# Last attention's opening re-dealt over GpSimd, ScalarE's queue and the block boundary; outputs stored inside the last stage

## The chip, the cores and the metric

The kernel runs on all 8 cores of one Trainium2 chip. Each core takes 4 of the 32 sequences (256 tokens of 128 features each) through the whole network; no core talks to another. The metric is device time in microseconds, that of the slowest core. Before the change the median is 765.88 us (2 runs, 764.51 and 767.24).

## The reference, cut to what matters

Twelve residual stages in a row, each `x = x + [0.5 *] f(layernorm(x))`: two feed-forward stages around each of four attentions. The change touches the opening of the last attention (with the end of the two feed-forward stages ahead of it) and the very end.

```python
    x = x + 0.5 * _L2_ffn_ref(_layernorm(x, axis=-1), ...)     # 16 experts, top 2
    x = x + 0.5 * _L3_ffn_ref(_layernorm(x, axis=-1), ...)
    x = x + _L3_attn_ref(_layernorm(x, axis=-1), ...)
    x = x + 0.5 * _L3_ffn_ref(_layernorm(x, axis=-1), ...)

def _L3_attn_ref(x, w_qkv, b_qkv, w_out, b_out):               # 16 heads of 8 features
        q, k, v = jnp.split(x @ w_qkv + b_qkv, 3, axis=-1)     # then to heads
        q = jax.nn.elu(q) + 1
        k = jax.nn.elu(k) + 1
        rot_q = apply_rope(q)
        rot_k = apply_rope(k)
        attn_num = jnp.einsum('bhid,bhjd->bhij', rot_q, rot_k)
        attn_denom = jnp.einsum('bhid,bhjd->bhij', q, k)
        attn_weights = attn_num / attn_denom
        out = jnp.einsum('bhij,bhjd->bhid', attn_weights, v)
        return out.transpose(0, 2, 1, 3).reshape(B, N, D) @ w_out + b_out
```

So each sequence needs two score products per head, one of the plain features (denominators) and one of the rotated ones (numerators), and the inverse of every denominator.

## The kernel before, in words

The order of the work is written out by hand. A stage is a function with one or two blocks; in a block each of the five engines (TensorE `tensor`, VectorE `vector`, ScalarE `scalar`, GpSimd `gpsimd`, SyncE `sync`) runs its own program in order, and semaphores tie them together. A block ends only when all five have ended theirs, and the next begins then. Between stages semaphores are cleared as well (line 185).

**The last attention, `att3`.** It has two blocks.

The **first block** finishes the expert stage before it and the whole first pass of the feed-forward stage `ffn3`, as 24 items (numbers 0 to 23; a gate and an up product, a tanh on ScalarE at L2146, two VectorE operations at L2054 and L2056, a down product at L2188). In their gaps it prepares sequences 0 and 1 of the attention. For sequence 0:

- `features` (L1912) adds the two halves of elu+1 into `feat`, queries and keys side by side. `times_cosine` (L1916), `swap` (TensorE, L1994), `turn_swapped` (VectorE, L1939) and `rotate` (L1921) make the rotated features `rot`.
- The products run in bf16, and their precision comes from cutting each number in three bf16 parts. Kind 0 is `feat`, kind 1 is `rot`. `round_first` (ScalarE, L1976) gives part 0, `cut_rest` (L1927) what is left, `round_second` (ScalarE, L1980) part 1, `cut_last` (L1932) part 2. In the first block kind 0 is cut by VectorE, kind 1 by GpSimd.
- `write` (L2026) sends the parts of one kind to memory, and `read` (L2040, L2042) fetches them back as the 72 rows that the products want, three DMAs for queries and three for keys per kind and half of the heads. All are on SyncE's queue, in the order write kind 0, read kind 0 half 0, write kind 1, read kind 1 half 0. The second halves are read at the start of the second block.
- TensorE ends the block with the denominators of the first two of the 8 pairs of heads (L2009), and with the swap of sequence 1.

The expert stage's last result is added by `add_half` (L2061), and VectorE and GpSimd then normalise it for the last feed-forward half: `norm_stats` (L333 to L343), `norm_pool` (GpSimd, L370), `norm_apply` (L355), a transpose on TensorE (L408) and `plain_in` (ScalarE, L1984), for which items 21 to 23 wait.

The **second block** is the attention proper, one turn per sequence and in it one step per pair of heads. ScalarE inverts the denominators as exp(-ln d) (L2378, L2382; one table load, L2403, ahead of the first). VectorE makes the error of the inverse (L2276, L2273) and numerator times inverse (L2287, L2284); GpSimd corrects three of four heads (L2327), VectorE the fourth (L2291). TensorE makes numerators and denominators (L2009) and the weighted values (L2430, L2433). The preparing of sequence t+2 runs in the gaps of turn t.

**The end.** The last stage `ffn3` adds two half results of 512 tokens to `x_all` (L1123). Then a block of its own stores `x_all` with two DMAs of 256 KB (L198, L199) and waits for both.

## Time and profile before

| | us |
|---|---|
| median of the runs | 765.88 |
| the profiled execution | 768.85 |
| its span, first to last instruction, slowest core (core 5) | 766.2 |
| busy on that core: PE / DVE / ACT / POOL | 650.5 / 464.0 / 312.7 / 215.7 |

All times of the trace are counted from the start of core 5's span. In the trace the first block of `att3` ends at about 614.5 us, and its second block ends at about 740 us. PE is TensorE, DVE VectorE, ACT ScalarE, POOL GpSimd, and SPq the queue of SyncE, on which a DMA's row shows its issue, not its transfer.

### The profile page before, as it was taken

What the parts mean: (1) busy time and instruction counts of PE and PEld (TensorE: products, weight loads), DVE (VectorE), ACT (ScalarE), POOL (GpSimd) and SP (SyncE); (2) the same over time, 40 slices, a digit from 0 to 9 for tenths busy, and PEclk for the clock granted to TensorE, in tenths of its full rate; (3) what the DMA queues carried; (4) which work ended last, traced back from release to release, by engine and by line L of the source; (5) the groups of instructions that cost most, each with busy time, mean ns of one, the idle gap of its engine ahead of it and who ended that gap; (6) DMA issues with size and microseconds to landing.
All of it is one profiled execution on the core that took longest, in us unless ns stands there. A gap on an engine that the chain in (4) does not pass through costs nothing. (4 is left out here: it accounts for less than half of the span.)

```text
span 766.2 us, 16500 instructions; the slowest of 8 cores (757.6 to 766.2 us)
## 1 busy us (share of the span) xinstructions
PE 650.5 (85%) x6744; PEld 445.4 (58%) x6744; DVE 464.0 (61%) x1089; ACT 312.7 (41%) x652; POOL 215.7 (28%) x192
## 2 busy tenths in 40 slices
PE   3899999876899898988877998679897759889887
PEld 2676777666477776766864556545454425445445
DVE  5776666648243535453476763557654478898964
ACT  1366656433345353523002232313233267567631
POOL 2223070001010202011001331113422458788640
PEclk9899999878999999999878999969998859999997
DMA  7600000010000000000000000000000233333101
GB/s 213 213 2 3 1 3 2 1 42 2 1 3 1 4 1 3 2 3 2 2 1 0 1 1 0 1 0 1 0 1 0 80 107 114 92 121 101 51 2 27
DMA packets 16235, 23.07 MB, mean 30 GB/s; under 512 B 1776, under 2 KB 12400, under 8 KB 16032
## 3 DMA queue, kind: packets, MB, share of 16 engines
q1 hardware_dynamic: 15104, 21.50, 9.3%
q8 instruction: 53, 0.87, 0.4%
q10 hardware_dynamic: 1056, 0.52, 0.3%
q14 instruction: 22, 0.18, 0.1%
HBM read 18.35 MB, written 3.67 MB: 29 GB/s over the span
## 5 line engine op out<-in xcount | busy, mean ns | idle before, releaser
L2327 POOL TENSOR_TENSOR att_w_fix<-att_miss,att_w 128x512 f32<-128x512 f32 x48 | 65.8, 1384 | 29.5 <-DVE att_w L2284 29.5
L1610 ACT ACTIVATE att_prob<-bank,att_low 128x256 f32<-128x256 f32 x128 | 50.2, 476 | 14.9 <-DVE att_low L1460 12.1
L2009 PE MATMUL bank<-att_q_rows,att_k_rows 72*128 72x256 bf16 x256 | 39.4, 286 | 18.2 <-DVE att_miss L2273 8.5
L1460 DVE TENSOR_REDUCE att_low<-bank 128x4 f32<-128x1024 f32 x32 | 39.1, 1223 | 23.9 <-PE bank L1701 23.9
L2604 POOL TENSOR_TENSOR att_moved<-att_masked,att_low 128x408 f32<-128x408 f32 x16 | 13.9, 868 | 140.7 <-DVE att_low L2555 140.7
L2430 PE MATMUL bank<-att_w,att_v 128*32 128x256 f32 x256 | 47.4, 409 | 2.1 <-POOL att_w_fix L2327 1.3
L2009 PEld LDWEIGHTS bank<-att_q_rows,att_k_rows 72*128 72x128 bf16 x256 | 22.2, 100 | 40.4 <-issue 12.7
L1695 PE MATMUL bank<-att_k,att_q_heads 64*64 64x256 f32 x512 | 40.2, 389 | 1.4 <-DVE att_q_steps L1418 0.8
L2433 PE MATMUL bank<-att_w_fix,att_v 128*32 128x256 f32 x192 | 41.1, 394 | 0.0
L878 PE MATMUL bank<-wt,ffn_xT 128*128 128x128 f32 x256 | 37.2, 314 | 3.3 <-PEq L185 3.3
L2378 ACT ACTIVATE att_inv<-bank 128x512 f32<-128x512 f32 x64 | 34.8, 599 | 11.9 <-PE bank L2009 11.9
L2738 PE MATMUL bank<-mix,prob_spread 128*102 128x128 f32 x256 | 32.3, 280 | 7.9 <-DVE prob_spread L2575 7.9
L878 PEld LDWEIGHTS bank<-wt,ffn_xT 128*128 128x128 f32 x256 | 36.2, 229 | 3.8 <-issue 3.8
L2146 ACT ACTIVATE att_th<-bank 128x512 f32<-128x512 f32 x24 | 14.3, 597 | 56.6 <-PE bank L2213 56.6
L2547 DVE COPY att_v<-bank 102x512 f32<-102x512 f32 x16 | 11.1, 691 | 43.5 <-PE bank L2715 43.5
L2382 ACT ACTIVATE att_inv<-att_inv 128x512 f32<-128x512 f32 x64 | 37.0, 638 | 0.0
L1715 PE MATMUL bank<-const,att_prob 128*128 128x128 f32 x256 | 36.0, 284 | 1.0 <-DVE att_probT L1454 1.0
L2658 ACT COPY att_mixed<-bank 102x512 f32<-102x512 f32 x32 | 18.8, 586 | 40.0 <-PE bank L2738 36.4
L2054 DVE SCALAR_TENSOR_TENSOR att_hid<-att_th,bank 128x512 f32<-128x512 f32 x24 | 16.4, 684 | 30.7 <-ACT att_th L2146 30.6
L2738 PEld LDWEIGHTS bank<-mix,prob_spread 128*102 128x102 f32 x256 | 29.6, 171 | 9.2 <-DVE prob_spread L2575 8.7
L2727 PE MATMUL bank<-att_k,q_spread 128*32 128x51 f32 x2048 | 29.5, 210 | 4.9 <-DVE att_masked L2552 2.7
L2273 DVE SCALAR_TENSOR_TENSOR att_miss<-bank,att_inv 128x512 f32<-128x512 f32 x48 | 31.3, 678 | 3.5 <-ACT att_inv L2382 3.5
(409 smaller groups left out, 1516.8 us busy)
## 6 DMA issues: line engine op xcount, KB each, us to landing
att_q_rows<-parts_dram SPq DMA_DIRECT2D x48, 96.0 KB
att_k_rows<-parts_dram SPq DMA_DIRECT2D x48, 96.0 KB
parts_dram<-att_parts SPq DMA_DIRECT2D x8, 384.0 KB, 3.3
wqkv<-in_L_attn_w_qkv_dram SPq DMA_DIRECT2D x1, 1536.0 KB, 9.7
const<-in_const_dram SPq DMA_DIRECT2D x1, 588.0 KB, 3.8
wd<-in_L_ffn_Wd_dram SPq DMA_DIRECT2D x1, 576.0 KB, 8.0
ffn_raw_int<-in_ffn_w_dram SPq DMA_DIRECT2D x1, 576.0 KB, 4.8
x_all<-in_L_attn_x_dram ACTq DMA_DIRECT2D x2, 256.0 KB, 5.0
```

The source lines that it names most:

```text
L878: last = pe.matmul(y_b[n % BANKS][:, k * P:(k + 1) * P], xT[:, t, k * P:(k + 1) * P], g["wt"][:, WE1 + e, :], start=True, stop=True)
L1460: dve.tensor_reduce(low[:, u % 2, :], unit_b[u % 2].rearrange("p half two c -> p (half two) c"), AX.X, ALU.max, negate=True).then_inc(low_ ...
L1610: last = act.activation(prob[:, u % 2, two, half, :], unit_b[u % 2][:, half, two, :], ACT.Exp, bias=low[:, u % 2, 2 * half + two:2 * half ...
L1695: pe.matmul(unit_b[u % 2][cols, half, two, :], q_heads[rows, t % 2, 4 * u + 2 * two + m, :, :].rearrange("p h i -> p (h i)"), k[rows, t % ...
L1715: last = pe.transpose(flip_b[two][:, (2 * j + half) * P:(2 * j + half + 1) * P], prob[:, u % 2, two, half, j * P:(j + 1) * P], c("ident"))
L2009: last = pe.matmul(banks[e][:, j * S:(j + 1) * S], k_rows[:, kind, 2 * p + e, j * P:(j + 1) * P], q_rows[:, kind, 2 * p + e, :], start=Tru ...
L2327: pool.tensor_tensor(flat(w_fix[:, place % 4]), miss[:, n % 4, :], flat(w[:, n % 6]), ALU.mult).then_inc(w_pool.sem, 1)
L2378: act.activation(inv[:, n % 4, :], den_b[n % DEN][:, :], ACT.Ln).then_inc(logged.sem, 1)
L2382: act.activation(inv[:, n % 4, :], inv[:, n % 4, :], ACT.Exp, scale=-1.0).then_inc(inverted.sem, 1)
L2430: last = pe.matmul(o_b[32 * grp:32 * grp + 32, 0:S], v[:, t % 2, j, at:at + 32], w[:, (2 * n + e) % 6, j, :], start=(m == 0 and j == 0), s ...
L2433: last = pe.matmul(o_b[32 * grp:32 * grp + 32, 0:S], v[:, t % 2, j, at:at + 32], w_fix[:, by_pool(2 * n + e) % 4, j, :], start=False, stop ...
L2738: last = pe.matmul(mix_b[half][0:BK, (u % 4) * P:(u % 4 + 1) * P], prob[:, u * BK:(u + 1) * BK], g["mix"][:, :, :].rearrange("p g i -> p ( ...
```

## The change

- **First queries and keys, kind 0.** `cut_rest` and `cut_last` of sequence 0 go from VectorE's program to GpSimd's, right after `times_cosine`, ahead of `norm_pool`; ScalarE's `round_second` for them moves ahead of `linear(1)`.
- **Kind 1.** ScalarE's `round_first` moves ahead of `plain_in`. The write of kind 1 is issued by ScalarE, after its `round_second`, and no longer by SyncE.
- **Reads.** The read of kind 0, second half, moves from the start of the second block to SyncE's end of the first.
- **Inverses.** The table load and the inverses of pair 0 move into the first block, at the end of ScalarE's program.
- **Order at the block's end.** TensorE swaps sequence 1 ahead of the last down product and the denominators; the denominators of pair 0 come ahead of the last down product. VectorE does `turn_swapped(1)` ahead of the last `add_half`.
- **Stores.** The block at the very end goes; SyncE stores each half of `x_all` inside the last stage's block as soon as it is added.

```diff
@@ network
+                elif n == STAGES[-1]:
+                    ffn3(nc, g, NB, names[n], True, (out_dram, stored))
                 else:
                     stages[n](nc, g, NB, names[n], True)
-        with nc.Block() as block:
-            @block.sync
-            def _(sp):
-                xv = x_all[:, :].rearrange("p (t d) -> p t d", d=P)
-                half = NB
-                sp.dma_start(out_dram[:, 0:half, :], xv[:, 0:half, :]).then_inc(stored.sem, 16)
-                sp.dma_start(out_dram[:, half:, :], xv[:, half:, :]).then_inc(stored.sem, 16)
-                sp.wait_ge(stored.sem, 32)
@@ ffn3
+            @block.sync
+            def _(sp):
+                out_dram, stored = store_to
+                for t in range(turns):
+
+                    sp.wait_ge(added.sem, added.at(t + 1, 1))
+                    sp.dma_start(out_dram[:, t * N:(t + 1) * N, :], x_tiles(g, t, N)).then_inc(stored.sem, 16)
+                sp.wait_ge(stored.sem, 16 * turns)
@@ att3, a helper (its lines stood in the second block's turn)
+        def inverses(act, t, p):
+            act.wait_ge(den_ps.sem, den_ps.at(t, p + 1))
+            for e in range(2):
+                n = t * HEADS + 2 * p + e
+
+                if n >= 4:
+                    act.wait_ge(roughed.sem, n - 3)
+                act.activation(inv[:, n % 4, :], den_b[n % DEN][:, :], ACT.Ln).then_inc(logged.sem, 1)
+            for e in range(2):
+                n = t * HEADS + 2 * p + e
+                act.wait_ge(logged.sem, n + 1)
+                act.activation(inv[:, n % 4, :], inv[:, n % 4, :], ACT.Exp, scale=-1.0).then_inc(inverted.sem, 1)
@@ att3, first block, vector
                         norm_apply(dve, g, norms[3], None, 1)
-                        cut_rest(dve, 0, 0)
-                        cut_last(dve, 0, 0)
...
                 ch.end()
+                turn_swapped(dve, 1)
                 add_half(1, LAST_Q1, o_b)
-                turn_swapped(dve, 1)
@@ gpsimd
                 times_cosine(pool, 0)
+                cut_rest(pool, 0, 0)
+                cut_last(pool, 0, 0)
                 norm_pool(pool, g, norms[3], None)
                 rotate(pool, 0)
                 cut_rest(pool, 0, 1)
-                pool.wait_ge(split.sem, split.at(0, 1))
                 cut_last(pool, 0, 1)
@@ sync
                 write(sp, 0, 0)
                 read(sp, 0, 0, 0)
-                write(sp, 0, 1)
                 read(sp, 0, 1, 0)
+                read(sp, 0, 0, 1)
@@ scalar
                         round_first(act, 0, 0)
+                        round_second(act, 0, 0)
                         linear(act, 1)
                         exponentials(act, 1)
-                        round_second(act, 0, 0)
+                        round_first(act, 0, 1)
                         plain_in(act, 1)
-                        round_first(act, 0, 1)
                         round_second(act, 0, 1)
+
+                        write(act, 0, 1)
                 round_first(act, 1, 0)
+                act.add_instruction(mybir.InstLoadActFuncSet(name=nc.get_next_instruction_name(), act_func_set_id=6))
+                inverses(act, 0, 0)
@@ tensor
                 down(len(items) - 2)
-                down(len(items) - 1)
+                pe.wait_ge(s["v_ready"].sem, 1)
+                swap(pe, 1)
                 pe.wait_ge(gated.sem, len(items))
                 denominators(pe, 0, 0)
+                down(len(items) - 1)
                 denominators(pe, 0, 1)
-                pe.wait_ge(s["v_ready"].sem, 1)
-                swap(pe, 1)
@@ second block, sync, scalar
-                for kind in range(2):
-                    read(sp, 0, kind, 1)
+                read(sp, 0, 1, 1)
...
-                        act.wait_ge(den_ps.sem, den_ps.at(t, p + 1))
...
+                        if t * PAIRS + p >= 1:
+                            inverses(act, t, p)
...
-                act.add_instruction(mybir.InstLoadActFuncSet(name=nc.get_next_instruction_name(), act_func_set_id=6))
                 each_turn(act, NB, turn)
```

ScalarE from the first rounding of kind 0 to the last three tanh of the first block, before and then changed (a CAST from `feat` or `rot` is `round_first`, one from `left` `round_second`, the COPY `plain_in`):

```order
L1976 CAST att_10_parts<-att_10_feat 128x2x256
L1961 ACTIVATE att_10_lin<-bank,col 128x256
L1962 ACTIVATE att_10_neg<-bank,col 128x256
L1961 ACTIVATE att_10_lin<-bank,col 128x256
L1962 ACTIVATE att_10_neg<-bank,col 128x256
L1967 ACTIVATE att_10_neg<-att_10_neg 128x512
L1980 CAST att_10_parts<-att_10_left 128x2x256
L1984 COPY ffn_xT<-bank 128x512
L1976 CAST att_10_parts<-att_10_rot 128x2x256
L1980 CAST att_10_parts<-att_10_left 128x2x256
L2146 ACTIVATE att_10_th<-bank 128x512 x3
```
```order
L1979 CAST att_10_parts<-att_10_feat 128x2x256
L1983 CAST att_10_parts<-att_10_left 128x2x256
L1964 ACTIVATE att_10_lin<-bank,col 128x256
L1965 ACTIVATE att_10_neg<-bank,col 128x256
L1964 ACTIVATE att_10_lin<-bank,col 128x256
L1965 ACTIVATE att_10_neg<-bank,col 128x256
L1970 ACTIVATE att_10_neg<-att_10_neg 128x512
L1979 CAST att_10_parts<-att_10_rot 128x2x256
L2000 COPY ffn_xT<-bank 128x512
L1983 CAST att_10_parts<-att_10_left 128x2x256
L2042 DMA parts_dram<-att_10_parts 128x6x256
L2161 ACTIVATE att_10_th<-bank 128x512 x3
```

Both roundings moved up by one piece of other work, and a DMA now stands in ScalarE's order between the last rounding and the tanh of item 21.

GpSimd in the same stretch, before and then changed (`left` is written by `cut_rest`, `parts` by `cut_last`):

```order
L1916 TENSOR_TENSOR att_10_part<-att_10_feat,const 128x512
L370 TENSOR_TENSOR att_10_norm_rstd<-att_10_norm_var,power 128x4
L1921 TENSOR_TENSOR att_10_rot<-att_10_rot,att_10_part 128x512
L1927 TENSOR_TENSOR att_10_left<-att_10_rot,att_10_parts 128x512
L1932 TENSOR_TENSOR att_10_parts<-att_10_left,att_10_parts 128x2x256
```
```order
L1919 TENSOR_TENSOR att_10_part<-att_10_feat,const 128x512
L1930 TENSOR_TENSOR att_10_left<-att_10_feat,att_10_parts 128x512
L1935 TENSOR_TENSOR att_10_parts<-att_10_left,att_10_parts 128x2x256
L364 TENSOR_TENSOR att_10_norm_rstd<-att_10_norm_var,power 128x4
L1924 TENSOR_TENSOR att_10_rot<-att_10_rot,att_10_part 128x512
L1930 TENSOR_TENSOR att_10_left<-att_10_rot,att_10_parts 128x512
L1935 TENSOR_TENSOR att_10_parts<-att_10_left,att_10_parts 128x2x256
```

Two operations now stand between `times_cosine` and the normaliser's `norm_pool`.

ScalarE at the boundary of the two blocks (the branches), before and then changed:

```order
L1976 CAST att_10_parts<-att_10_feat 128x2x256
L2045 UNCONDITIONAL_BRANCH
L2364 UNCONDITIONAL_BRANCH
L2403 ACT_TABLE_LOAD
L2378 ACTIVATE att_10_inv<-bank 128x512 x2
L2382 ACTIVATE att_10_inv<-att_10_inv 128x512 x2
L1980 CAST att_10_parts<-att_10_left 128x2x256
```
```order
L1979 CAST att_10_parts<-att_10_feat 128x2x256
L2190 ACT_TABLE_LOAD
L1992 ACTIVATE att_10_inv<-bank 128x512 x2
L1996 ACTIVATE att_10_inv<-att_10_inv 128x512 x2
L2061 UNCONDITIONAL_BRANCH
L2382 UNCONDITIONAL_BRANCH
L1983 CAST att_10_parts<-att_10_left 128x2x256
```

The table load and the four operations of the first pair now stand ahead of the boundary.

## Rows read from the trace of the kernel before

**Rows 1.** Spans: core, us from first to last instruction, mean granted TensorE clock.
```profile
core 5: 766.2 us, clock 0.918
```

**Rows 2.** Windows: length, PE, PEld, DVE, ACT, POOL busy; PE clock, DMA share, GB/s.
```profile
617.20:630.00 12.80, 8.79 (x33) 3.52 (x34) 11.85 (x24) 7.91 (x17) 7.23 (x7) 0.50 0.39 121
```

**Rows 3.** Timeline, first block: start us, us, engine line operation, tiles, count [idle before].
```profile
587.86 0.68 DVE L1912 TENSOR_TENSOR att_feat<-att_lin,att_neg 128x512 f32<-128x512 f32 x1
588.57 0.62 ACT L1976 CAST att_parts<-att_feat 128x512 bf16<-128x512 f32 x1 [2.08 <-DVE att_feat L1912]
588.62 1.27 POOL L1916 TENSOR_TENSOR att_part<-att_feat,const 128x512 f32<-128x512 f32 x1 [3.96 <-DVE att_feat L1912]
...
591.67 0.48 ACT L1961 ACTIVATE att_lin<-bank,col 128x256 f32<-128x256 f32 x1 [2.48 <-PE bank L1989]
...
592.28 0.17 DVE L335 TENSOR_TENSOR att_norm_apart<-att_norm_stats 128x4 f32<-128x4 f32 x1
...
592.90 0.16 DVE L343 SCALAR_TENSOR_TENSOR att_norm_var<-att_norm_mv 128x4 f32<-128x4 f32 x1
593.14 1.01 POOL L370 TENSOR_TENSOR att_norm_rstd<-att_norm_var,power 128x4 f32<-128x4 f32 x1 [3.25 <-DVE att_norm_var L343]
...
594.11 1.26 POOL L1921 TENSOR_TENSOR att_rot<-att_rot,att_part 128x512 f32<-128x512 f32 x1
594.18 2.13 DVE L355 SCALAR_TENSOR_TENSOR xn<-x_all,att_norm_mean,att_norm_rstd 128x128 f32<-128x128 f32 x4 [1.12 <-POOL att_norm_rstd L370]
...
595.67 1.17 PE L408 MATMUL bank<-const,xn 128*128 128x128 f32 x4 [4.04 <-DVE xn L355]
596.23 0.68 DVE L1927 TENSOR_TENSOR att_left<-att_feat,att_parts 128x512 f32<-128x512 f32 x1
...
597.47 0.58 ACT L1984 COPY ffn_xT<-bank 128x512 f32<-128x512 f32 x1
...
598.31 0.40 SPq L2026 DMA_DIRECT2D parts_dram<-att_parts  x1
...
600.59 1.15 POOL L1932 TENSOR_TENSOR att_parts<-att_left,att_parts 128x512 bf16<-128x512 f32 x1 [0.79 <-ACT att_parts L1980]
...
601.98 0.60 ACT L2146 ACTIVATE att_th<-bank 128x512 f32<-128x512 f32 x1 [1.53 <-PE bank L2213]
```

**Rows 4.** Timeline, SyncE's queue and the start of the second block.
```profile
601.65 0.80 SPq L2040 DMA_DIRECT2D att_q_rows<-parts_dram  x1
...
606.00 1.29 SPq L2026 DMA_DIRECT2D parts_dram<-att_parts  x1
...
610.35 0.67 SPq L2040 DMA_DIRECT2D att_q_rows<-parts_dram  x1
...
613.85 0.65 SPq L2042 DMA_DIRECT2D att_k_rows<-parts_dram  x1
...
615.12 1.28 ACT L2403 ACT_TABLE_LOAD   x1 [7.49 <-PEq L2045]
...
617.17 1.03 PE L2009 MATMUL bank<-att_q_rows,att_k_rows 72*128 72x256 bf16 x4 [5.66 <-DMA att_k_rows<-parts_dram]
...
618.05 0.69 DVE L2276 TENSOR_TENSOR att_miss<-bank,att_inv 128x512 f32<-128x512 f32 x1 [5.81 <-ACT att_inv L2382]
...
619.25 0.68 DVE L2287 TENSOR_TENSOR att_w<-bank,att_inv 128x512 f32<-128x512 f32 x1
```

**Rows 5.** Timeline, second block: a small VectorE operation beside one of GpSimd.
```profile
620.61 1.65 POOL L2327 TENSOR_TENSOR att_w_fix<-att_miss,att_w 128x512 f32<-128x512 f32 x1 [6.96 <-DVE att_w L2284]
...
621.56 0.72 DVE L335 TENSOR_TENSOR att_apart<-att_stats 128x2 f32<-128x2 f32 x1
```

**Rows 6.** Timeline, the end of the program.
```profile
760.88 0.69 DVE L1123 TENSOR_TENSOR x_all<-bank,x_all 128x512 f32<-128x512 f32 x1 [1.45 <-PE bank L1166]
...
762.74 0.50 SPq L199 DMA_DIRECT2D out_dram<-x_all  x1
```

**Rows 7.** Timeline, SyncE's queue near the start: the longest single DMA issue.
```profile
14.95 6.81 SPq L1534 DMA_DIRECT2D wg<-in_L_ffn_Wg_dram  x1
```

More of the change, by code:

```diff
@@ L1080, in _, with ffn3 @@
                 down(LAST1)
-def ffn3(nc, g, NB, pre, handed):
+def ffn3(nc, g, NB, pre, handed, store_to):
     N, NH = 4, 3
@@ L2371, in turn @@
                     for p in range(PAIRS):
-                        act.wait_ge(den_ps.sem, den_ps.at(t, p + 1))
-                        for e in range(2):
-                            n = t * HEADS + 2 * p + e
-                            if n >= 4:
-                                act.wait_ge(roughed.sem, n - 3)
-                            act.activation(inv[:, n % 4, :], den_b[n % DEN][:, :], ACT.Ln).then_inc(logged.sem, 1)
-                        for e in range(2):
-                            n = t * HEADS + 2 * p + e
-                            act.wait_ge(logged.sem, n + 1)
-                            act.activation(inv[:, n % 4, :], inv[:, n % 4, :], ACT.Exp, scale=-1.0).then_inc(inverted.sem, 1)
+                        if t * PAIRS + p >= 1:
+                            inverses(act, t, p)
                         if p == 2 and t >= 1:
```

## The prediction

> **What bounds the kernel now.** I read the spans of the cores first: core 5 is the slowest, 766.2 us [rows 1]. The chain of waits followed back from the end covers only the last stage, so I read the opening of the last attention in the timeline, engine by engine, and then asked in the windows what limits the stretch behind it. The reader is to see three delays one behind the other.
>
> The first is in VectorE's order. Kind 0 of sequence 0 is ready at 587.86 + 0.68 = 588.54 and its first part is rounded from 588.57 to 589.19, but VectorE cuts the rest only at 596.23, since a whole normalisation stands in between in its program; so SyncE writes the parts out at 598.31 [rows 3]. The second is in SyncE's order. GpSimd has cut kind 1 by 600.59 + 1.15 = 601.74 [rows 3], but its write stands behind six reads of kind 0 and is issued at 606.00, 4.26 us late; its reads go out from 610.35 to 613.85 + 0.65 = 614.50 [rows 4]. The third is the boundary of the blocks, which waits for that last read: ScalarE had been idle for 7.49 us when its table load began at 615.12, and VectorE's first work of the second block, which needs the inverses, starts at 618.05; TensorE's numerators, released by the last keys, run at 617.17 [rows 4].
>
> From there VectorE sets the pace: 11.85 of 12.80 us busy between 617.2 and 630, while TensorE has 8.79 us of work in it at a mean granted clock of 0.50, its lower level of 1.2 GHz [rows 2]. So how much earlier VectorE starts is what the opening is worth.
>
> **The change, part by part.**
>
> *Cuts of kind 0 on GpSimd.* GpSimd is free at 588.62 + 1.27 = 589.89 and idle until 593.14 [rows 3]. cut_rest there costs 1.15 (the operation of that size at 600.59), round_second on ScalarE 0.62 (as at 588.57), cut_last 1.15 [rows 3]; with 0.05 for each hand-over that is 591.05, 591.72, 592.92, and the write goes at 592.97, 5.34 us sooner. ScalarE's linear(1) waits for TensorE until 591.67 anyway [rows 3], so the moved rounding costs it 0.05. The Trainium skill (GPSIMD Engine Reference, Engine selection) sends element-wise work with two inputs to VectorE, GpSimd being about half as fast; the rows have 1.15 against 0.68, so by that rule this is a loss of 0.94 us for the two cuts. By the rows the place in the order is worth more than that.
>
> *What the cuts hold up.* VectorE's small operations of the normalisation begin at 592.28, inside the new cut_last (591.77 to 592.92). The nearest row for such a meeting is in the second block: a VectorE subtraction with both inputs in SBUF took 0.72 instead of 0.17 us and ended at 622.28 as GpSimd's operation ended at 622.26 [rows 3, 5]. So I charge 0.6 us (592.92 less 592.33): variance, reciprocal root, rotate and the normalised rows all come 0.6 later than in [rows 3]. If nothing meets it is 0; if the cuts too are stretched to the 1.65 of [rows 5] it is 1.6. I take 0.6, since the meeting lasts that long by the rows. The Trainium skill (SBUF — State Buffer, SBUF: two separate sides) says that GpSimd and a VectorE operation with two SBUF inputs take one port pair in turn, each holding it for a whole instruction; the trace's 0.72 agrees.
>
> *Kind 1.* rotate ends at 594.11 + 1.26 + 0.6 = 595.97. round_first follows at once: 596.62; cut_rest 597.82. plain_in waits for the transposes, 595.67 + 1.17 + 0.6 = 597.44, and runs at 597.47 as it did [rows 3], so item 21 starts when it did. round_second comes behind it, 598.05 to 598.67, cut_last ends at 599.87, and ScalarE issues the write at 599.92 instead of 606.00: 6.08 us sooner. An issue took 0.40 to 1.29 [rows 3, 4], so ScalarE is free by 601.21 and the tanh of item 21, due at 601.98 [rows 3], is covered by 0.77 us. Without that cover every tanh behind it would be late by the excess.
>
> *Landing and reads.* A write lands 3.34 us after its issue with nothing else under way (598.31 to 601.65) and 4.35 us with six reads under way (606.00 to 610.35) [rows 3, 4]. The new one overlaps six reads (596.31 to about 600.7): I take 4.35, so 604.27. SyncE then issues twelve reads, not six: six took 4.15 (610.35 to 614.50), so twelve take 8.3 and end at 612.6. The last keys of kind 1 land within 617.17 - 613.85 = 3.32 us of their issue [rows 4], by 611.1. SyncE is now the last engine of the block. The inverses follow denominators that stood at 609.6 before and come no later now; table load, two logarithms and two exponentials took 615.12 to 618.05, 2.93 us, of which the load of 1.28 now precedes the denominators [rows 4]: done by about 611.8. The swap, the last down product and turn_swapped only change places, and end by about 611.
>
> *The boundary.* 614.50 to 615.12 was 0.62 [rows 4], so the second block begins at about 613.2 and VectorE at 613.3 instead of 618.05: 4.75 us sooner. The first product with the inverse came 1.20 after that (619.25) [rows 4]; the numerators, 1.03 long from 613.3, are ready for it.
>
> *The six reads moved ahead of the boundary* cost it 4.15 us on SyncE; without them the boundary would fall with ScalarE's 611.8. They are needed only by the fifth pair, so nothing gains from them. Reads of kind 1's second half move up with the block.
>
> *Stores.* Before, the last sum ends at 761.57, the second store goes at 762.74 and the span ends at 766.2, 3.46 us after [rows 1, 6]. Now that store goes at 761.6, which alone gives 1.2 us; but the clearing of semaphores, part of the 1.17 us between 761.57 and 762.74, now follows the store. Its cost lies between nothing and 0.8; I take half, so the gain is 0.8 us, between 0.4 and 1.2. The first store lies beside the second half of the stage.
>
> **Sum.** 4.75 + 0.8 = 5.55 us. The profiled execution took 768.85 us, 2.65 above its span; 768.85 - 5.55 = 763.3. It stood 2.97 above the median of 765.88, and against the median that is **760.3 us**, 0.7% less. With the port meeting at 0 and the landing at 3.34 the opening gives 6.35, with 1.2 at the end 7.55: 758.3. With the cuts at 1.65 it gives 3.75, with 0.4 at the end 4.15: 761.7. The two runs lie 1.4 either side of their median, so this case alone spans 757 to 763.
>
> **Rivals.**
>
> *SyncE becomes the bound (20%).* The write on another queue may not overtake the six reads but wait for them: 4.36 us of reads and then 3.34 give 607.6, twelve reads end at 615.95, the block at 616.6, and VectorE starts 1.45 sooner; with the end 2.25 in all, **763.6 us**. For it: twelve reads in a row on a queue whose six held up a write by 4.26. Against: the write at 606.00 came right behind six reads and landed in 4.35. The Trainium skill (DMA: Bandwidth & Descriptors, Issuing engines are not separate DMA queues) says that transfers of all queues run on the same 16 engines and interleave, and that a second issuing engine saves only issue time; in this trace that issue time was 4.26 us of reads ahead.
>
> *The gain is given back inside the attention (10%).* Only the stores count: 0.8, **765.1 us**. For it: GpSimd and TensorE have waits of their own later. Against: VectorE's 11.85 of 12.80 [rows 2] leaves no slack to swallow an earlier start.
>
> *ScalarE is held by its DMA (5%).* A DMA issue can hold an engine: one took 6.81 us early on [rows 7]. Held so, ScalarE is free at 606.73 instead of by 601.98, the tanh of items 21 to 23 are 4.75 late, the write lands at 610.07 to 611.1, twelve reads end at 618.4 to 619.4, and VectorE starts at 619.1 to 620.1, later than 618.05; less 0.8 at the end that is 0.3 to 1.3 us slower, **766.2 to 767.2 us**. It decides from an issue of about 5.6 to 6.6 us on. Against: with six reads ahead the issue took 1.29 [rows 4].
>
> That the change does less than it says is excluded by the order of instructions, which shows every move.
>
> **How the numbers follow.** The forecast has 62%, the rivals 20, 10 and 5; 3% are left for what I don't see. 760.3 is the likeliest case's. The range, 756.8 to 764.6, holds that case whole and the first rival, and leaves out the other two. A measurement tells about 2% from no change, that is 15.3 us; no case comes near it on either side, so within 2% has 0.97, faster 0.02, slower 0.01.
>
> **What would show it.** GpSimd's cut_rest near 589.9 in this count; a write of kind 0 about 5 us sooner; ScalarE's DMA before the tanh of item 21, and that tanh not later; VectorE's normalisation about 0.6 later behind cut_last; SyncE's last read as the last event before the boundary; numerators with no wait for keys; VectorE about 4.75 us nearer to item 21 than before; the second store right behind the last sum. It would be wrong if ScalarE's DMA row were several us long, if the numerators still waited for keys, if VectorE showed new waits between the fifth and eighth pair, or if the span did not shrink by what the boundary moved.

## The result, and the profile after

The changed kernel takes 762.76 us (median of 15 runs) against 767.31 us (14 runs) for the kernel before: a ratio of 0.9939, 95% interval 0.9919 to 0.9958, or some 4.7 us less; the medians count every run, while the ratio leaves out the three runs of 15 and two of 14 in which some cores ran at a lower granted clock. I had forecast 760.3 us and 5.55 us less. The forecast stood against a median of two runs, 765.88; the many runs put that base 1.43 us higher, and the gain came out about 1 us smaller. That small difference hides a larger one: two terms were worth more than I reckoned, and about 2 us were given back at a place that I had taken for fixed. That the number still came close is luck, as errors of opposite sign cancelled.

The profiled execution takes 762.89 us, its slowest core spans 761.1. The view of the cores (us from the first to the last instruction, mean granted TensorE clock), to be set beside [rows 1]:

```profile
core 1: 753.0 us, clock 0.933
...
core 3: 760.9 us, clock 0.923
...
core 6: 761.1 us, clock 0.925
```

**The opening**, core 6, from the timelines of GpSimd, VectorE, SyncE's queue and ScalarE (start, length, engine, line, what, idle before). The features start at 587.30:

```profile
589.29 1.17 POOL L1930 TENSOR_TENSOR att_left<-att_feat,att_parts 128x512 f32<-128x512 f32 x1
591.19 1.15 POOL L1935 TENSOR_TENSOR att_parts<-att_left,att_parts 128x512 bf16<-128x512 f32 x1 [0.73 <-ACT att_parts L1983]
591.73 0.63 DVE L329 TENSOR_TENSOR att_norm_apart<-att_norm_stats 128x4 f32<-128x4 f32 x1
592.37 0.40 SPq L2042 DMA_DIRECT2D parts_dram<-att_parts  x1
597.98 1.15 POOL L1935 TENSOR_TENSOR att_parts<-att_left,att_parts 128x512 bf16<-128x512 f32 x1 [0.74 <-ACT att_parts L1983]
599.16 0.38 ACTq L2042 DMA_DIRECT2D parts_dram<-att_parts  x1
601.31 0.60 ACT L2161 ACTIVATE att_th<-bank 128x512 f32<-128x512 f32 x1 [3.42 <-PE bank L2232]
603.24 0.65 SPq L2056 DMA_DIRECT2D att_q_rows<-parts_dram  x1
609.99 1.15 ACT L1996 ACTIVATE att_inv<-att_inv 128x512 f32<-128x512 f32 x2
610.90 0.65 SPq L2058 DMA_DIRECT2D att_k_rows<-parts_dram  x1
612.31 0.65 SPq L2056 DMA_DIRECT2D att_q_rows<-parts_dram  x1
612.35 0.69 DVE L2295 TENSOR_TENSOR att_miss<-bank,att_inv 128x512 f32<-128x512 f32 x1 [1.74 <-PEq L2061]
```

Kind 0 is cut on GpSimd and written at 592.37; kind 1 is written by ScalarE at 599.16, without holding the tanh at 601.31, which waits for TensorE. The twelve reads end at 611.55, behind the inverses at 611.14, and VectorE's first product with the inverse starts at 612.35: 25.05 us after the features instead of 618.05 - 587.86 = 30.19 [rows 3, 4].

**The end**, same core, timelines of VectorE and SyncE's queue; the store now stands right behind the last sum, and the span ends 3.21 us after that sum instead of 4.63 [rows 1, 6]:

```profile
757.20 0.69 DVE L1117 TENSOR_TENSOR x_all<-bank,x_all 128x512 f32<-128x512 f32 x1 [1.25 <-PE bank L1169]
...
757.92 0.38 SPq L1135 DMA_DIRECT2D out_dram<-x_all  x1
```

**In between** something was lost. I cut each core's timeline at four instructions of VectorE: the features, the first product with the inverse, the last sum of the attention (128x256), the last sum of all. Slowest core before (5) and after (6), in us:

| piece | before | after | saved |
|---|---|---|---|
| start of the features | 587.86 | 587.30 | 0.56 |
| opening: features to first product with the inverse | 30.19 | 25.05 | 5.14 |
| second block: to the last sum of the attention | 122.09 | 124.30 | -2.21 |
| last stage: to the end of the last sum | 21.43 | 21.24 | 0.19 |
| tail: to the end of the span | 4.63 | 3.21 | 1.42 |
| span | 766.2 | 761.1 | 5.1 |

The first row is not the change's doing: it lies ahead of all that was moved, and the features start anywhere from 580.3 to 587.9 us by core before and from 580.9 to 587.3 after. Averaged over the eight cores, the savings of the five pieces are 0.10, 4.98, -1.39, -0.50 and 1.32, together 4.5: the last stage gives something back too, which the slowest core hides, since its last stage was already long before.

Over all cores the second block took 121.75 to 122.43 before; after, five of eight took 124.13 to 124.34, two 122.7, and core 1 took 121.51. The last stage took 21.24 on six cores; before, 21.24 to 21.43 on three and 19.80 on five. The instructions of the second block are the same but for the moved reads and inverses, so the cores of one run can be set side by side. Windows of core 6 at 36, 42, 78 and 124 us after its first product (length, busy TensorE, weight loads, VectorE, ScalarE, GpSimd; granted clock, DMA share, GB/s):

```profile
648.35:654.35 6.00, 4.09 (x18) 1.83 (x19) 6.00 (x10) 1.35 (x4) 5.29 (x5) 0.67 0.30 87
654.35:660.35 6.00, 5.48 (x33) 3.07 (x31) 4.60 (x9) 4.39 (x10) 3.50 (x3) 0.76 0.21 57
690.35:696.35 6.00, 5.33 (x28) 2.41 (x25) 5.17 (x9) 3.23 (x7) 4.15 (x3) 0.72 0.55 166
736.35:742.35 6.00, 4.26 (x9) 1.91 (x8) 2.40 (x12) 1.88 (x2) 1.02 (x1) 0.74 0.01 3
```

The same windows of core 1, whose second block took 121.51:

```profile
643.07:649.07 6.00, 3.82 (x18) 1.74 (x19) 6.00 (x10) 1.35 (x4) 5.53 (x5) 0.72 0.32 98
649.07:655.07 6.00, 5.48 (x41) 3.44 (x40) 5.92 (x11) 4.98 (x10) 4.63 (x4) 1.00 0.16 45
685.07:691.07 6.00, 6.00 (x48) 3.31 (x46) 6.00 (x11) 4.12 (x9) 4.79 (x5) 1.00 0.44 149
```

In the windows at 42 and 78 us core 6 runs at a granted clock of 0.76 and 0.72 where core 1 runs at 1.00, and there its VectorE does 4.60 and 5.17 us of work where core 1's does 5.92 and 6.00. At 42 us both have TensorE busy for 5.48 us, but core 6 gets through 33 products in it and core 1 through 41. ScalarE's logarithms date the steps. Core 6, then core 1:

```profile
654.55 1.07 ACT L1992 ACTIVATE att_inv<-bank 128x512 f32<-128x512 f32 x2
655.51 1.15 ACT L1996 ACTIVATE att_inv<-att_inv 128x512 f32<-128x512 f32 x2
658.27 0.37 ACT L1958 COPY att_xT<-bank 128x256 f32<-128x256 f32 x1 [1.61 <-PE bank L374]
658.54 1.09 ACT L1992 ACTIVATE att_inv<-bank 128x512 f32<-128x512 f32 x2
...
691.13 1.10 ACT L1992 ACTIVATE att_inv<-bank 128x512 f32<-128x512 f32 x2
692.08 1.18 ACT L1996 ACTIVATE att_inv<-att_inv 128x512 f32<-128x512 f32 x2
696.03 1.09 ACT L1992 ACTIVATE att_inv<-bank 128x512 f32<-128x512 f32 x2 [2.77 <-PE bank L2025]
```

```profile
649.54 1.08 ACT L1992 ACTIVATE att_inv<-bank 128x512 f32<-128x512 f32 x2
650.50 1.15 ACT L1996 ACTIVATE att_inv<-att_inv 128x512 f32<-128x512 f32 x2
651.84 0.37 ACT L1958 COPY att_xT<-bank 128x256 f32<-128x256 f32 x1 [0.19 <-PE bank L374]
652.11 1.09 ACT L1992 ACTIVATE att_inv<-bank 128x512 f32<-128x512 f32 x2
...
684.67 1.10 ACT L1992 ACTIVATE att_inv<-bank 128x512 f32<-128x512 f32 x2
685.63 1.18 ACT L1996 ACTIVATE att_inv<-att_inv 128x512 f32<-128x512 f32 x2
687.96 1.09 ACT L1992 ACTIVATE att_inv<-bank 128x512 f32<-128x512 f32 x2 [1.15 <-PE bank L2025]
```

One step takes 658.54 - 654.55 = 3.99 us on core 6 and 2.57 on core 1, a later one 4.90 and 3.29: 3 us together, and each time ScalarE waits longer for TensorE, which is at its lower level there. From the first of these logarithms in the block to the last, all the other steps agree on the two cores to within 0.3 us, all but one of them to within 0.04. So the theory with which I went to the experiments: the opening and the stores gave 6.6 us on the slowest core, and falls of TensorE's clock inside the second block took 2.2 back. The rivals: the stores carry all of it; ScalarE's queue carries the opening; the new order of reads and cuts itself lengthens the second block, and the clock only follows.

### The profile page after: what moved, and what is told of

Same layout as the page of the kernel before. It is cut to its first block and busy times, and to the rows that moved or that the text cites. A ratio compares the mean times of both kernels' runs of the same rounds, so it can differ in the third digit from the quotient of the medians.

```text
span 761.1 us, 16488 instructions; the slowest of 8 cores (752.2 to 761.1 us)
## 1 busy us (share of the span) xinstructions
PE 648.6 (85%) x6744; PEld 443.0 (58%) x6744; DVE 463.2 (61%) x1087; ACT 312.6 (41%) x652; POOL 218.0 (29%) x194
## 5 line engine op out<-in xcount | busy, mean ns | idle before, releaser
L872 PE MATMUL bank<-wt,ffn_xT 128*128 128x128 f32 x256 | 34.8, 300 | 3.3 <-PEq L185 3.3
L872 PEld LDWEIGHTS bank<-wt,ffn_xT 128*128 128x128 f32 x256 | 33.7, 216 | 3.7 <-issue 3.7
```

Source lines behind the costliest of these rows:

```text
L872: last = pe.matmul(y_b[n % BANKS][:, k * P:(k + 1) * P], xT[:, t, k * P:(k + 1) * P], g["wt"][:, WE1 + e, :], start=True, stop=True)
```

## The experiments

### The stores by themselves, and everything but the stores

The kernel before with the stores moved; and the changed kernel with them back in a block of their own.

```diff
 # stores alone (against the kernel before), and the reverse against the changed one
+                elif n == STAGES[-1]:
+                    ffn3(nc, g, NB, names[n], True, (out_dram, stored))
...
-        with nc.Block() as block:
-            @block.sync
-            def _(sp):
...
```

> The kernel before with only the stores moved into the last stage. If the stores' gain is what the traces of before and after differ by at the end, the tail from the end of the last sum to the end of the span falls from 4.33 to 4.86 us to 3.2, the opening and the second block of the last attention stay at 30 and 122 us, and the time falls by 1.3 us against before (ratio 0.998). If I had sized it right in the prediction, the tail falls by 0.8. If the clearing of semaphores behind the store costs as much as the earlier store gains, the tail stays at 4.4.

Measured: 764.41 us, ratio 0.9977 (0.9959 to 0.9995). The tail is 3.20 to 3.28 us on every core, 4.50 in the median before: 1.3 us, not the 0.8 of the prediction.

> The changed kernel with the stores left in a block of their own at the end, so the opening's part of the change alone. My theory: the first product with the inverse comes 25 to 25.6 us after the features instead of 29.6 to 30.7, the second block gives 2 us of that back in most cores (124.2 instead of 122.1), the tail is 4.3 to 4.9 us, and the time is 1.3 us above the changed kernel's, 3.3 us below before's (ratio 0.9955). Rival: the stores carry the whole of the measured difference; then the time is before's.

Measured: 764.27 us, ratio 0.9967 (0.9945 to 0.9990); opening 25.23 to 25.93, tail 4.4. The stores do not carry all of it. But my expectation missed in one point: only one core has a second block of 124.18, the others 122.3 to 122.7, with an opening only half a microsecond longer. A fixed cost of the new order would not do that.

### The opening, piece by piece

The write of kind 1 back on SyncE:

```diff
                 read(sp, 0, 0, 0)
+                write(sp, 0, 1)
                 read(sp, 0, 1, 0)
...
-                        write(act, 0, 1)
```

> The changed kernel with the write of kind 1 put back on SyncE, behind its six reads of kind 0, instead of on ScalarE. My theory: now that kind 0 is written 5 us sooner, the six reads end at about 599.3 in the changed trace's count (595.16 plus 4.15), when the cuts of kind 1 end at 599.13; so the write goes out only about 0.2 us later, and the second block begins within 0.3 us of the changed kernel's, at 25.0 to 25.9 us after the features. Rival: ScalarE's queue is worth the several us that the write had stood behind the reads (4.26 before); then the block begins 4 us later, at 29.

Measured: 763.31 us, ratio 0.9957 (0.9937 to 0.9976); opening 24.99 in the median, 25.13 in the changed kernel. With kind 0 cut early, ScalarE's queue is worth nothing. Core 1, timelines of GpSimd and of SyncE's queue:

```profile
593.91 1.15 POOL L1935 TENSOR_TENSOR att_parts<-att_left,att_parts 128x512 bf16<-128x512 f32 x1 [0.74 <-ACT att_parts L1983]
...
594.74 0.65 SPq L2058 DMA_DIRECT2D att_k_rows<-parts_dram  x1
595.43 0.55 SPq L2042 DMA_DIRECT2D parts_dram<-att_parts  x1
```

The cut ends at 595.06, the six reads at 595.39, the write goes at 595.43: once kind 0 is written early, its reads are out of the way.

The cuts of kind 0 back on VectorE:

```diff
                         norm_apply(dve, g, norms[3], None, 1)
+                        cut_rest(dve, 0, 0)
+                        cut_last(dve, 0, 0)
...
                 times_cosine(pool, 0)
-                cut_rest(pool, 0, 0)
-                cut_last(pool, 0, 0)
...
+                pool.wait_ge(split.sem, split.at(0, 1))
                 cut_last(pool, 0, 1)
```

ScalarE's second rounding goes back behind the exponentials with them, and its copy of the transposed rows ahead of the first rounding of kind 1.

> The changed kernel with the two cuts of kind 0 back on VectorE behind the normalisation, and ScalarE's second rounding back behind the exponentials. My theory: kind 0 is written at about the old place (10.4 us after the features, 5.4 later than now), but kind 1's cuts come only 2 us later than now and its write no longer waits behind reads; SyncE's twelve reads start with kind 0 some 5 us later, and the block then begins about 3 us later than the changed kernel's, at 28 us after the features. Rival 1: the cuts do not matter while kind 1's write is on ScalarE's queue; then 25. Rival 2: they carry the whole gain; then 30.

Measured: 762.59 us, ratio 0.9953 (0.9935 to 0.9972). The opening is 26.98 in the median, 1.85 us longer than in the changed kernel (I had expected 3), yet the time is the same: the second block is 121.75 to 122.12 on all eight cores. Two microseconds lost at the opening came back behind it. The write of kind 1, here still on ScalarE, goes 13.92 us after the features; in the kernel before, on SyncE, it went at 18.1 (606.00 - 587.86). So with late cuts ScalarE's queue does count.

The table load and the first inverses back in the second block:

```diff
                 round_first(act, 1, 0)
-                act.add_instruction(mybir.InstLoadActFuncSet(...))
-                inverses(act, 0, 0)
```

> The changed kernel with the table load and the first two inverses back at the start of the second block. My theory: SyncE's last read still sets the boundary, so the block begins as in the changed kernel, but the first product with the inverse comes 2.9 us later (load 1.28, two logarithms, two exponentials), at 28 us after the features; this is then the piece of the change that carries most of the 5 us, with the cuts' 2.0. The second block runs from that product on, 122 to 124.3. Rival: what ends the first block is ScalarE's inverses, not SyncE; then the boundary comes earlier by up to 2 us and only 1 us is lost.

Measured: 766.62 us, ratio 0.9996 (0.9975 to 1.0017); opening 27.96. Core 5, timelines of SyncE's queue, ScalarE and VectorE:

```profile
611.20 0.65 SPq L2058 DMA_DIRECT2D att_k_rows<-parts_dram  x1
...
612.46 1.28 ACT L2409 ACT_TABLE_LOAD   x1 [5.29 <-PEq L2061]
...
615.39 0.69 DVE L2293 TENSOR_TENSOR att_miss<-bank,att_inv 128x512 f32<-128x512 f32 x1 [4.65 <-ACT att_inv L1996]
```

The boundary stays behind SyncE's last read, and 615.39 - 612.46 = 2.93 us are added, as worked out from [rows 4]. The time rises by 3.9 us, more than the opening lost; what the rest is stays open. Undone one by one, the inverses are worth 2.8 us of opening, the cuts 1.85, the write nothing. These don't simply add: either early cuts or ScalarE's queue frees the write of kind 1 from the reads ahead of it, and undoing one leaves the other in place. The new order at the block's end, on TensorE and VectorE, was not undone by itself.

### Is it the order, or the moment at which the block starts?

Four copies of 128x512 on ScalarE at the end of the first block, whose results nobody reads:

```diff
                 inverses(act, 0, 0)
+                act.wait_ge(gated.sem, len(items))
+                for to in (th[:, 0, :], th[:, 1, :], share[:, 0, :], share[:, 1, :]):
+                    act.copy(to, flat(neg[:, :, :]))
```

> The changed kernel with four extra copies of 128x512 on ScalarE at the end of the first block, whose results nobody reads: they move the block boundary about 1.8 us later and change nothing behind it. It then starts where the kernel with the cuts on VectorE starts (27.0 us after the features), whose second block took 122.0 instead of 124.2. My theory, that the length of the second block hangs on where its TensorE waits fall relative to the clock's changes and not on which engine cuts: the second block falls to about 122 here too, and the 1.8 us cost almost nothing in the end (within 0.5 us of the changed kernel). Rival: the cuts on GpSimd or the earlier reads lengthen the second block by themselves; then it stays at 122.7 to 124.3 and the time rises by 1.8 us.

Measured: 760.86 us, ratio 0.9926 (0.9898 to 0.9955). The opening is 26.18, 1.05 us longer (I had expected 1.8), and the second block is 122.29 to 122.44 on all eight cores; the last stage is 19.80 on six. Work added for nothing made this kernel no slower; its median is 1.9 us lower, its ratio some 1 us, and the intervals overlap, so it is not shown to be faster. Core 1, the windows at 42 and 78 us:

```profile
655.66:661.66 6.00, 5.48 (x36) 2.87 (x35) 5.93 (x11) 5.00 (x10) 4.49 (x4) 0.85 0.03 9
691.66:697.66 6.00, 5.33 (x42) 2.80 (x42) 6.00 (x11) 4.73 (x10) 4.71 (x4) 1.00 0.49 154
```

The order of the work is that of the changed kernel, and the loss is gone: that rival falls. To see what goes with the loss, I took the granted clock of each core in windows of half a microsecond, and noted where the first low stretch in the middle of the second block begins, counted from the first product with the inverse. The kernel before, the changed one, the six above and the next one, 72 cores:

| first fall in the middle, us after the start | how long it stays low | cores | second block, us |
|---|---|---|---|
| 37.7 to 38.3 | 6.8 | 15 | 124.02 to 124.46 |
| 38.5 to 39.0 | 3.4 | 16 | 121.46 to 121.79 |
| 39.2 to 41.1 | 3.4 | 41 | 121.86 to 122.79 |

The first group falls again at 78.7 to 79.3, on the step that takes 4.90 us; the second has no second fall; in the third it comes at 70.2 to 71.8 or not at all. The length goes with the fall and not with the kernel: the changed one has cores in all three groups. Nor does the length of the opening by itself say which group a core gets: with the write on SyncE, openings of 24.97 and 25.01 us were followed by a fall at 40.9, and openings of 24.56 and 25.47 by one at 37.9 and 37.7. The last stage is as sharp: 21.23 to 21.25 us on the 31 cores where a fall begins 123.9 to 127.1 us after the start, 19.79 to 19.81 on 35; six more ran it at a granted clock of about 0.8 and took 21.4 to 21.6.

### The reads back behind the boundary

```diff
                 read(sp, 0, 1, 0)
-                read(sp, 0, 0, 1)
...
-                read(sp, 0, 1, 1)
+                for kind in range(2):
+                    read(sp, 0, kind, 1)
```

> The changed kernel with the six reads that were moved ahead of the block boundary back behind it, so that ScalarE's inverses end the first block instead of SyncE's last read. In the changed trace these end at 611.14 and 611.55, so the second block begins about 0.4 us sooner, 24.6 us after the features on most cores. What that is worth shall follow from where TensorE's clock falls next, not from the start alone. Over 56 cores of the kernel before, the changed one and five variants, the second block took 124.0 to 124.5 us where the first fall in its middle came 37.7 to 38.3 us after its first product with the inverse, 121.5 to 121.8 where it came at 38.5 to 38.9, and 121.9 to 122.8 where it came at 39.2 to 41.1. Starting 0.4 us sooner moves the fall from 37.8 to 38.1 to about 38.2 to 38.5, just at the edge: my theory is that the cores fall in two groups, some at 124.0 to 124.5 and some at 121.5 to 121.8, each as its own fall says, and that with eight cores and the slowest one counting, the time is 762 if a late core is in the first group and 759.5 if not. Rival: the block's length belongs to the order of the work in the change; then it is 122.7 to 124.3 as there whatever the fall's place, and the time is 0.4 us less, 762.4.

Measured: 759.65 us (four runs, 759.24 to 760.49), ratio 0.9926 (0.9904 to 0.9949). I had expected the start 0.4 us sooner and cores in two groups; it is 0.99 sooner (opening 24.14), and all cores are in one. Core 7, timelines of SyncE's queue and ScalarE, and the windows at 42 and 78 us:

```profile
606.99 0.65 SPq L2058 DMA_DIRECT2D att_k_rows<-parts_dram  x1
611.21 0.65 SPq L2056 DMA_DIRECT2D att_q_rows<-parts_dram  x1
...
609.79 1.15 ACT L1996 ACTIVATE att_inv<-att_inv 128x512 f32<-128x512 f32 x2
611.22 0.62 ACT L1983 CAST att_parts<-att_left 128x512 bf16<-128x512 f32 x1 [0.28 <-PEq L2061]
```

```profile
653.25:659.25 6.00, 5.48 (x40) 3.31 (x39) 5.94 (x11) 5.04 (x10) 4.50 (x5) 0.97 0.13 37
689.25:695.25 6.00, 5.87 (x46) 3.35 (x47) 6.00 (x11) 4.13 (x8) 4.79 (x4) 1.00 0.45 146
```

The boundary comes 0.28 us after ScalarE's end, where it had come 0.76 after SyncE's last read. The first fall lands at 38.7 to 39.0, past the edge, on all eight cores rather than on some, and all eight second blocks take 121.56 to 121.79 us. The last stage is 21.24 on all eight, with a fall at 124.0 to 124.4. Of all kernels run this has the lowest median: all four of its runs lie below the changed kernel's median, by 2.3 to 3.5 us. But the kernels were not all timed on one chip; set against the kernel before as timed beside each, the gain over the changed kernel is only some 1 us, the intervals overlap, and the ratio is that of the kernel with the four copies. Against the changed kernel, then, the blocks are shown to be shorter, the time is not.

### Keeping the clock up with matmuls that nobody reads

On core 6 of the changed kernel the first fall in the middle begins 0.8 us after a wait of TensorE of 2.68 us. So the idea was that work in such waits holds the clock up. The work was matmuls of 128x256 in fp32 into an unused half bank, in the second step of turns 1 and 2 (16 and 10), and at the end of the attention (8, 4 and 6).

```diff
+                        if p == 1 and t in (1, 2):
+                            filler((16, 10)[t - 1], o_b[:, S:2 * S])
                         if p >= 2:
                             values(t, p - 2)
...
                 values(NB - 1, PAIRS - 2)
+                filler(8, o_b[:, S:2 * S])
                 values(NB - 1, PAIRS - 1)
+                filler(4, den_b[0][:, 0:S])
                 outputs(NB - 1)
+                filler(6, den_b[0][:, 0:S])
```

> The changed kernel with 16 and 10 matmuls of 128x256 that nobody reads, on TensorE ahead of the weighted values of the seventh pair of turn 0 and of turn 1 (in the second step of turns 1 and 2), where TensorE otherwise stands idle 2.68 and 1.62 us and its granted clock then falls to half. My theory, that the 2 us given back inside the second block are TensorE's clock falling after these gaps and staying low for 6.8 us instead of 3.4: with the gaps shortened to about 1.0 and 0.6 us the clock stays high there, the second block falls from 124.2 to about 120 (122.1 without any give-back, and before's too had two falls), and the time falls by 2 to 4 us against the changed kernel, to 759 to 761. Rival 1: the give-back is the order of the work (transfers and cuts that meet differently), the clock only follows; then the second block stays at 124.2. Rival 2: the extra matmuls are late for the denominators; then it gets longer by up to 2.8.

Measured: 762.97 us, ratio 0.9957 (0.9940 to 0.9974). The clock never fell in the middle on any core, but the fillers were four times as long as I had reckoned. Core 4, TensorE's timeline:

```profile
644.57 7.07 PE L2419 MATMUL bank<-const 128*128 128x256 f32 x32
```

Each of the 16 calls stands as two matmuls and takes 0.44 us. They took 7.07 us of a wait of 2.68, so the second block came to 124.06 to 125.49 instead of the 120 that I had expected: a high clock, and no gain.

> The changed kernel with 8, 4 and 6 such unread matmuls in TensorE's waits at the very end of the last attention (ahead of its last weighted values, ahead of its last output product, and behind it). In the cores whose last stage takes 21.24 instead of 19.80 us the clock falls there. My theory, that this is the clock again: the last stage takes 19.80 on all cores, the second block stays at 122.7 to 124.3, and the time falls by up to 1.4 us. Rival: the gap of 1.74 us at the boundary of the two blocks alone lets it fall; then it stays at 21.24 in about as many cores, and the six behind the last output may cost up to 0.4.

> Both sets of unread matmuls in the changed kernel. If both falls of the clock are what gives time back, the second block is about 120 and the last stage 19.80 on all cores, and the time is 3 to 5 us below the changed kernel's: 758 to 760, ratio to before about 0.989. If only the sets in the middle work, 759 to 761; if neither, 762.8.

Measured: 766.72 us, ratio 1.0002 (0.9987 to 1.0017), and 768.56 us, ratio 1.0020 (1.0001 to 1.0038). The same mis-sizing: the last stage is 21.90 on all cores, though the clock is high in it, because it starts behind the fillers; the second block is 125.8 to 128.7.

With 4 and 2 in the middle; and then with 2 more at the end of the first block, 2 ahead of the fourth denominators, and 2, 1 and 1 at the end:

```diff
-                            filler((16, 10)[t - 1], o_b[:, S:2 * S])
+                            filler((4, 2)[t - 1], o_b[:, S:2 * S])
```

> As in the kernel with 16 and 10 unread matmuls, but with 4 and 2: that kernel's trace shows that one of them takes 0.44 us (16 of them 7.07) where I had reckoned with 0.107, so they filled the waits of 2.68 and 1.62 us and held TensorE up by 4.4 and 2.8 us more. Its clock never fell in the middle of the attention. Taking those 7.2 us from its 124.1 to 125.5 leaves 117 to 118.3 for the second block; what VectorE needs there may end that sooner. With 4 and 2 (1.76 and 0.88 us, less than the waits) my theory gives a second block of 118 to 120.5 and a time of 758.5 to 760.5, ratio to the kernel before 0.989 to 0.993. Rival 1: so few do not keep the clock up; then 122.7 to 124.3 and 762.8. Rival 2: the time is given back by something other than the clock, which only follows; then 122 or more with a high clock.

> The same 4 and 2, and besides 2 at the end of the first block and 2 ahead of the fourth denominators (in the waits of 2.03 and 2.51 us at the opening of the second block), and 2, 1 and 1 in the waits at the end of the attention (1.31, 0.55 and about 1). If the clock is what the openings and ends lose by too: the granted clock of the first 12 us of the second block rises above 0.6, the last stage takes 19.80 on all cores, and the time is 1 to 3 us below that with 4 and 2 alone. Rival: VectorE's 12 of 12 us busy there decide, so the opening gains nothing by a higher clock, and only the last stage's 1.4 us on some cores can be had: 0 to 1 us.

Measured: 766.13 us, ratio 1.0001 (0.9978 to 1.0023), and 762.27 us, ratio 0.9968 (0.9946 to 0.9990). I had expected a second block of 118 to 120.5 and 758.5 to 760.5 us from the first; it missed. So few mostly don't remove the falls, they move them: on core 0 of the first kernel the fall comes at 44.7 us after the start instead of 38, and the slow step moves with it. ScalarE's logarithms on core 0 of the first kernel, then on core 1, which has no fall in the middle:

```profile
648.83 1.08 ACT L1992 ACTIVATE att_inv<-bank 128x512 f32<-128x512 f32 x2
651.38 1.09 ACT L1992 ACTIVATE att_inv<-bank 128x512 f32<-128x512 f32 x2
658.62 1.07 ACT L1992 ACTIVATE att_inv<-bank 128x512 f32<-128x512 f32 x2
...
654.39 1.08 ACT L1992 ACTIVATE att_inv<-bank 128x512 f32<-128x512 f32 x2
656.94 1.09 ACT L1992 ACTIVATE att_inv<-bank 128x512 f32<-128x512 f32 x2
662.53 1.06 ACT L1992 ACTIVATE att_inv<-bank 128x512 f32<-128x512 f32 x2
```

The step that takes 3.99 us on core 6 of the changed kernel takes 2.55 on both; the next one takes 7.24 on core 0, where the clock falls at 651.4, and 5.59 on core 1. The block of core 0 takes 124.30. On two cores of the first kernel and one of the second a low stretch of 10.2 us begins at 78.6 or 78.7, and the block takes 127.4. That spread is more than any gain, but it shows the cause: within one kernel, the step that meets the fall is the one that takes longer. The other fillers settled two things. Those at the end took the fall out of the last stage (19.80 on all eight cores). Those at the opening raised the clock there (on cores 2, 5 and 6 it is low for 3.4 us instead of 10.2), and it bought at most 0.3 us (124.35, 121.29 and 124.44, against 124.30, 121.62 and 124.24 on the cores of the first kernel with the same falls behind the opening): VectorE decides there. Core 5 of this kernel and core 1 of the first have no fall left in the middle, and take 121.29 and 121.62: with a high clock from the opening on, the block is about as long as in the best group of the table. No run kept the clock up on every core at no cost, so that rests on two cores.

## Why the prediction was off, point by point

- **Cuts of kind 0 on GpSimd.** As forecast: 1.17 and 1.15 us, write 5.07 us after the features instead of 10.45 [rows 3]. With the cuts put back on VectorE the opening was 1.85 us longer, so the place in the order outweighs the speed here. The Trainium skill (GPSIMD Engine Reference, Engine selection) would leave such work to VectorE; in this place the measurement decides against that. The time of the kernel with the cuts put back stayed the same only because of what followed behind the boundary.
- **The meeting with VectorE.** Charged 0.6, measured 0.46 (the row's own end, 592.28 + 0.17 [rows 3], would have given 0.47): the small subtraction took 0.63 instead of 0.17 [rows 3] and ended at 592.36, GpSimd's cut at 592.34. The Trainium skill (SBUF — State Buffer, SBUF: two separate sides) has two such operations take their shared port pair in turn; the two ends agree with that.
- **The write on ScalarE.** Issued 11.86 us after the features, landing 4.08 (I took 4.35), tanh untouched: rivals 1 and 3 did not come. But the 6.08 us that I counted for the queue were not the queue's alone: with kind 0 early, SyncE issues the write only 0.3 us later (12.19 in the median). The Trainium skill (DMA: Bandwidth & Descriptors, Issuing engines are not separate DMA queues) has a second issuing engine save issue time alone; these 0.3 us agree, and the opening was no longer for them.
- **Reads, inverses, boundary.** Twelve reads 8.31 us (8.3), end 24.25 after the features (612.6 - 587.86 = 24.74 forecast), boundary 0.76 (0.62): the opening gained 5.14 on the slowest core, 5.0 between the medians, against 4.75. I had seen that the six reads hold the boundary back; without them it comes 0.99 sooner.
- **Stores.** Forecast 0.8, at most 1.2; measured 1.3 by themselves. The term was mis-sized: I took half of a bound of 0.8 for the clearing of semaphores. No row gives that bound, and behind the store no such cost shows: from the store's issue to the end of the span it is 3.46 us before and 3.18 after.
- **The step that failed** is "So how much earlier VectorE starts is what the opening is worth." VectorE sets the pace for the first 12 us of the second block, where [rows 2] shows it; further in, TensorE's lower clock adds some 3 us to two steps together. Whether it falls on them is decided within a few tenths of a microsecond: a first fall at 38.3 us or earlier goes with a block at least 2.2 us longer than one at 38.5 to 39.0. On the slowest core that took back 2.21 of 5.14 us. It is rival 2 in outcome, in part; I had set that rival aside with 12.8 us of a busy VectorE, which say nothing of the 110 us behind them. The sign that I had named came too: the span shrank by less than the boundary and the stores moved. I had read the clock of 0.50 behind the boundary and never asked where it falls next.

What stays open: why the same wait of TensorE is followed by a fall sooner on one core than on another. In the changed kernel it lasts 2.68 us on core 6, where the clock falls 0.8 us after it for 6.8 us, and 2.69 on core 0, where it falls 2.3 us after it for 3.4. Two kernels with a shifted start had all eight cores in one group, but no run shows what sets a fall off.

## What to carry to other kernels

An earlier start is worth its microseconds only if the stretch behind it keeps its length: cut the trace at the same few instructions on every core, before and after, and compare piece by piece. If a piece with unchanged instructions changes its length, look at the granted clock there; then delay the start by a harmless microsecond, which tells the moment from the order of the work. And undo a change piece by piece even when it won: here one piece was worth nothing beside another that did the same, and one, the reads ahead of the boundary, cost a microsecond of opening.

## What the hardware showed that I had not expected

- A core's second block takes 121.5 to 122.8 or 124.0 to 124.5 us by where TensorE's granted clock falls, with nothing in between, over 72 cores and nine kernels.
- A fall need not cost much: 3.4 us at the lower level that begin 38.5 to 39.0 us after the start cost at most half a microsecond (blocks of 121.46 to 121.79, against 121.29 and 121.62 with no fall but with unread matmuls in them); on core 6 of the changed kernel a stretch as long at 79.0, where ScalarE waits for TensorE, goes with a step 1.6 us longer.
- The same step of the same kernel took 7.24 us on a core whose granted clock fell in it and 5.59 on one where it did not.
- A product of 128x256 in fp32 took 0.44 us a call at the high clock, as two matmuls in the trace.
- A block boundary took 0.76 us behind SyncE's last read and 0.28 behind ScalarE's last exponential; behind ScalarE's four copies it took 0.27. What makes the difference is not shown.
